# VectorE's part of stage one written out without a loop, and its splits of the expert weights moved inside a step

## The chip, the cores and the metric

The kernel runs on one core of a Trainium2 chip. The time is that of the whole program on the device, in microseconds (us), as the median of several runs; lower is better. Five engines of the core work side by side, each through its own list of instructions, and they meet only at semaphores: TensorE (PE, its weight loads PEld), VectorE (DVE), ScalarE (ACT), GpSimd (POOL) and SyncE (SP), which here issues DMAs.

## What is computed

An image tower with one layer. 128 images are cut into 14 x 14 = 196 patches of 588 numbers each, and every patch is turned into a token of 128 numbers; a class token comes first, so that an image has 197 tokens.

```python
h = _L0_tok_ref(x, W, b, token, pos)                       # patches @ W.T + b, class token, positions
h = h + _L0_attn_ref(_layernorm(h), lambda_real, ...)      # a complex linear recurrence over the 197 tokens, state of 128
h = h + _L0_ffn_ref(_layernorm(h), w_gating, gamma, w1, w2)  # each token to its best of 6 experts
```

The recurrence is `state = lambda_bar * state + B_bar @ u`, read out as `2 * real(C @ state) + D * u`. The expert layer takes for each token the largest of six logits, gives it a gate weight (from the largest and second largest probability), and computes `gate * (gelu(norm(x) @ w1[e]) @ w2[e])`, with 128 to 512 to 128 numbers.

## The kernel before

**Two stages.** Stage one goes over the tokens in order: 49 steps of 4 tokens for all 128 images (`NQ` = 49, `TQ` = 4). It embeds the patches, normalises, runs the recurrence, computes the logits, picks each token's expert and writes the token's row with an indirect DMA into the list of that expert in HBM. Stage two reads the lists back in tiles of 512 rows and runs the expert's two layers on them.

**A step of stage one is spread over three indices.** In step m, PE embeds the tokens of step m (`embed`, L517 and L518, 40 matmuls), turns and feeds those of a = m - 1 (`turned_normal` L575, `inputs` L600 and L605), and reads out those of b = m - 2 (`outputs`, L539 to L542); DVE, ACT and POOL do the rest for a, b and for c = m - 3 (routing). The order of PE within a step is: embed, outputs of the first two tokens, turn, ranks, outputs of the other two, inputs. The outputs of the second token (`rhs_odd`, L539) wait for the first new state, which DVE writes at L1212; the turn waits for ACT's normalised tokens `u_b` (L789), which wait for DVE's `nmr` (L1182), POOL's `rs` (L1345, a power) and DVE's moments (L1157, L1169).

**DVE's order within a step** is written by hand in `step` (from L1042): statistics (L1058, L1157), moments (L1169, L1066), then two rounds of the recurrence (L1203, L1210, L1212). Between these a list `late` is worked off: L1070 `top`, `below`, `nmr`, L1080 `key`, L1086 `key_top`, `chosen`, then `r_shift` (L1096) and `r_scaled`. `r_shift` waits for POOL's power over `rows` (L1345, 128 x 8 elements). Behind the list come the sums for the gate, the low part of `u_t` for PE (`hidden<-u_f`), the places for the lists, and the rows with the logits.

**Loops.** Each engine has its own text of stage one: the first 7 steps written out (`U` = 7), then a loop of 6 passes with 7 steps in each (steps 8 to 49), then steps 50 to 52 written out. The loop's turn is at L1288 for DVE, L639 for PE, L831 for ACT, L1408 for POOL. Before the loop and behind it the step numbers are constants; inside it they are registers.

**The expert weights** are prepared during the loop, one expert a pass. SP loads `w1` and `w2` of expert i (`load_expert`, in the third step of a pass, once `w_low` says that expert i - 1 is done). ACT makes the high parts: `w1_high_part` (L774, L775) behind its step with q = 4, `w2_high_part` (L779) behind that with q = 5. DVE makes the low parts, called splits here, each one subtraction of 128 x 512 numbers with both inputs in SBUF: `w1_low_part` behind its whole step with q = 5, and `w2_low_part` behind that with q = 6, which is the last of the pass. The second raises `w_low`. In the trace they are `w_all<-w_full,w_all` and `w_all<-raw,w_all` (L901).

Of the kernel before, what the change touches and what calls it, by code (L numbers as in the profile page):

```python
# [33 lines left out]
NQ = (SEQ - 1) // TQ  # L34
U = 7
XB = 4
E = 6
# [49 lines left out]
def build(nc, x_main, x_tail, w_main, w_tail, marks, cls, vecs, pos, b_ri, c_hp, c_ph, wg, w1, w2, consts, out):  # L87
    with ExitStack() as ctx:
# [206 lines left out]
        def exists(m):  # L295

            return not isinstance(m, int) or 0 <= m <= NQ
# [48 lines left out]
        def one_expert(i):  # L346

            return bass.ds(i - 1, 1)
# [527 lines left out]
        def _(dve):  # L876
# [23 lines left out]
            def tt(o, x, y, op):  # L900
                return dve.tensor_tensor(o, x, y, op)  # L901
# [87 lines left out]
            def w1_low_part(i):  # L989
                dve.wait_ge(w1_high, i)  # L990
                w = w_all[:, one_expert(i), :, :].rearrange("p o s f -> p (o s) f")
                tt(w[:, 1, :], w1_full[:], w[:, 0, :].bitcast(F32), ALU.subtract)

            def w2_low_part(i):
                dve.wait_ge(w2_high, i)
                w = w_all[:, one_expert(i), :, :].rearrange("p o s f -> p (o s) f")
                tt(w[:, 3, :], raw[:, 1], w[:, 2, :].bitcast(F32), ALU.subtract).then_inc(w_low, 1)
# [41 lines left out]
                dve.tensor_tensor(xn_t[:, 1, :], ps_xt[:], xn_t[:, 0, :].bitcast(F32), ALU.subtract)\  # L1039
                    .then_inc(xtl_ready, 1)  # L1040

            def step(m, q):  # L1042
                a, b, c = m - 1, m - 2, m - 3
                late = []
                looks_ahead = isinstance(m, int) and m == NQ + 1
# [138 lines left out]

                    late += [shift1]
                if exists(c):
                    late += [r_key, r_keytop, r_chosen, r_shift, r_scaled]

                if exists(b):

# [92 lines left out]
                    add_rows(0 if nb == 1 else 1)  # L1283
                    logits()

            for q in range(U):
                step(q + 1, q)
            with dve.Fori(1, NQ // U) as i:  # L1288
                first = i * U
                for q in range(U):  # L1290
                    step(first + (q + 1), q)
                    if q == 5:
                        w1_low_part(i)
                    if q == 6:
                        w2_low_part(i)
            for m in range(NQ + 1, NQ + 4):
                step(m, (m - 1) % U)
            dve.wait_ge(base_ready, NQ + 1)
            dve.tensor_copy(base_i[:], base[0:1, 0, :]).then_inc(ends_ready, 1)

# [291 lines left out]
```

## Time and profile before

| | |
|---|---|
| runs shown | 873.46, 871.4 and 876.55 us; median 873.46 |
| the profiled execution | 872.26 us, its span (first to last instruction) 870.4 us |
| busy, share of the span | PE 94%, PEld 87%, DVE 78%, ACT 53%, POOL 72% |
| mean granted clock of TensorE | 0.976 of full speed |
| stage one, PE's embeds of steps 1 to 49 | 13 to 485 us |
| stage two | from about 507 us to the end |

The page gives the busy time of each engine over the span and in 40 slices; the views behind it give, for a stretch or an engine, the instructions in order of time with the idle time before each and what ended it, and the chain of work that ended last. In that chain, "issue" is time in which the engine waited for nothing that the profile shows, and a name such as DVEq is DVE's sequencer, which runs branches and register work and not the arithmetic.

### The profile page before, as it was taken

The numbers are of one execution on the slowest core, as the hardware profiler recorded it, in microseconds if no ns is written. First come the engines' busy times: TensorE is split into PE (matmuls) and PEld (weight loads), VectorE is DVE, ScalarE is ACT, GpSimd is POOL, SyncE is SP. The second block draws the span as 40 slices with busy tenths as digits, with TensorE's granted clock in tenths as the row PEclk, the third lists the DMA queues.
The fourth block names the chain that finished last, engine by engine and source line by source line (L and its number), as shares of the span: only waits on it lengthen the run. The fifth ranks groups of instructions, "written<-read, shape, count | busy, mean of one in ns | idle before, by whom it ended". The sixth has DMA issues, their size and how long they took to land.

```text
span 870.4 us, 21627 instructions
## 1 busy us (share of the span) xinstructions
PE 819.9 (94%) x6076; PEld 759.8 (87%) x6076; DVE 679.2 (78%) x2995; ACT 465.6 (53%) x1044; POOL 630.6 (72%) x762
## 2 busy tenths in 40 slices
PE   6999999999899899899899879999999999999992
PEld 6899998999899899899899757888888888888881
DVE  4687887887878787778787877887888878878872
ACT  2334343443344334344335337878878878788781
POOL 0168876887787687677688778877787887877663
PEclk7999999999999999999999889999999999999996
DMA  6535445344444444444432244778777878878760
GB/s 213 175 128 187 175 144 180 136 180 159 145 151 180 160 146 141 155 162 173 162 141 83 83 127 128 244 230 310 252 276 263 297 255 284 285 243 303 239 236 8
DMA packets 69130, 164.02 MB, mean 188 GB/s; under 512 B 10380, under 2 KB 44680, under 8 KB 55745
## 3 DMA queue, kind: packets, MB, share of 16 engines
q1 hardware_dynamic: 55398, 136.67, 45.4%
q0 software_dynamic: 12960, 26.26, 9.2%
q10 hardware_dynamic: 704, 0.40, 0.2%
q14 instruction: 50, 0.41, 0.2%
q8 instruction: 18, 0.29, 0.1%
HBM read 77.48 MB, written 28.84 MB: 122 GB/s over the span
## 4 chain that ended last, share of the span: by engine, by line
PE 77%; DVE 9%; issue 6%; POOL 4%; ACT 2%; DMA 1%; SPq 0%; POOLq 0%; DVEq 0%; ACTq 0%
PE ps_h L517 15%; PE ps_oo L653 5%; PE ps_oo L650 5%; PE ps_oo L651 5%; PE ps_oo L539 4%; PE ps_oo L542 4%; PE ps_bu L600 4%; PE ps_oo L541 4%; PE ps_h L518 4%; PE ps_rank L682 3%; PE ps_h L673 3%; PE ps_bu L653 2%; PE ps_ut L575 2%; PE ps_bu L651 2%; PE ps_bu L650 2%
## 5 line engine op out<-in xcount | busy, mean ns | idle before, releaser
L1526 POOL DMA_INDIRECT out<-xm,place_i x208 | 240.3, 1155 | 70.8 <-issue 51.0
L1361 POOL DMA_INDIRECT lists<-rows,dest x197 | 198.5, 1007 | 56.3 <-issue 47.3
L789 ACT ACTIVATE u_b<-h_b,nmr,rs 128x128 f32<-128x128 f32 x197 | 81.2, 482 | 275.3 <-DVE nmr L1182 275.3
L517 PE MATMUL ps_h<-wm,xm 128*128 128x128 f32 x1568 | 209.7, 277 | 6.1 <-DMA wt<-pos 6.1
L517 PEld LDWEIGHTS ps_h<-wm,xm 128*128 128x128 f32 x1568 | 193.6, 194 | 6.3 <-issue 6.3
L1319 DVE TENSOR_TENSOR hidden<-xm,hidden 128x512 fp32r<-128x512 f32 x156 | 103.4, 691 | 59.8 <-ACT xm L863 59.8
L1345 POOL TENSOR_TENSOR rows<-ve,half_t 128x8 f32<-128x8 f32 (+1 forms) x50 | 81.6, 1633 | 4.2
L1345 POOL TENSOR_TENSOR ve<-mv,eps_t 128x4 f32<-128x4 f32 (+1 forms) x100 | 20.1, 201 | 82.9 <-DVE mv L1169 81.9
L518 PE MATMUL ps_h<-wt,xt 81*128 81x128 f32 x392 | 76.2, 275 | 0.0
L653 PE MATMUL ps_oo<-hidden,w_t 128*128 128x512 f32 x176 | 70.0, 398 | 1.1 <-DVE hidden L1319 1.1
L650 PE MATMUL ps_oo<-hidden,w_t 128*128 128x512 f32 x176 | 69.9, 397 | 0.0
L651 PE MATMUL ps_oo<-hidden,w_t 128*128 128x512 f32 x176 | 69.4, 394 | 0.0
L862 ACT ACTIVATE hidden<-ps_bu 128x512 fp32r<-128x512 f32 x104 | 62.9, 605 | 10.1 <-PE ps_bu L653 8.4
L1031 DVE TENSOR_SCALAR h_b<-xm 128x128 f32<-128x128 f32 x208 | 62.7, 367 | 0.0
L518 PEld LDWEIGHTS ps_h<-wt,xt 81*128 81x128 f32 x392 | 60.0, 193 | 0.0
L1308 DVE SCALAR_TENSOR_TENSOR xm<-ps_rank,xm 128x128 f32<-128x128 f32 x208 | 58.2, 342 | 1.9 <-PE ps_rank L682 1.9
L600 PE MATMUL ps_bu<-hidden 128*128 128x256 f32 x392 | 58.7, 292 | 0.7 <-ACT hidden L808 0.7
L1058 DVE BATCH_NORM_STATS2 st<-rows 128x6 f32<-128x128 f32 x197 | 46.9, 280 | 14.5 <-issue 13.2
L852 ACT ACTIVATE u_b<-ps_oo 128x512 f32<-128x512 f32 x52 | 31.1, 599 | 49.0 <-PE ps_oo L653 41.0
L1345 POOL TENSOR_TENSOR rs<-ve,half_t 128x4 f32<-128x4 f32 (+1 forms) x50 | 51.3, 1026 | 3.9
L539 PE MATMUL ps_oo<-rhs_odd,u_f 128*128 128x140 f32 x198 | 41.3, 291 | 12.0 <-DVE states L1212 12.0
L600 PEld LDWEIGHTS ps_bu<-hidden 128*128 128x128 f32 x392 | 49.6, 189 | 0.9 <-ACT hidden L808 0.9
(283 smaller groups left out, 2197.2 us busy)
## 6 DMA issues: line engine op xcount, KB each, us to landing
w_t<-w_all SPq DMA_DIRECT2D x55, 1024.0 KB, 4.9
xm<-x_main SPq DMA_DIRECT2D x49, 1024.0 KB
xm<-lists SPq DMA_DIRECT2D x44, 264.0 KB, 5.7
xt<-x_tail SPq DMA_DIRECT2D x49, 152.0 KB
out<-xm,place_i POOLq DMA_INDIRECT x208
lists<-rows,dest POOLq DMA_INDIRECT x197, 2.3
raw<-w SPq DMA_DIRECT2D x12, 256.0 KB, 3.5
xm<-lists SPq DMA_DIRECT2D x16, 132.0 KB
```

What stands on the lines that cost most here:

```text
L517: pe.matmul(ps_h[:, rows_t], xm[:, XSLOT[q], c, rows_t], wm[:, c, :], start=(c == 0), stop=False)
L518: last = pe.matmul(ps_h[:, rows_t], xt[:, XSLOT[q], rows_t], wt[:, XSLOT[q], :], start=False, stop=True)
L539: pe.matmul(o, u_f[:, own, t * B:(t + 1) * B], rhs_even[:] if even else rhs_odd[:], start=True, stop=False, skip_group_check=True)
L600: pe.matmul(ps_bu[:, c, 0:2 * B].rearrange("p (k b) -> p k b", k=2), bt[:, part, c, w, :], u[:, 0, 1 - w], start=(part == 0 and w == 0), s ...
L650: pe.matmul(out_ap, wh, xh, start=start, stop=False)
L651: pe.matmul(out_ap, wl, xh, start=False, stop=False)
L653: return pe.matmul(out_ap, wh, xl, start=False, stop=stop)
L789: last = act.activation(u_b[:, t, :], h_b[:, XSLOT[slot(q, 1)], t, :], ACT.Identity, bias=nmr1[:, t:t + 1], scale=rs1[:, t:t + 1])
L1319: dve.tensor_tensor(hidden[:, 1, c, :], full[c], hidden[:, 0, c, :].bitcast(F32), ALU.subtract).then_inc(low_done, 1)
L1345: return pool.tensor_tensor(o, x, y, op)
L1361: pool.indirect_dma_start(out=lists, out_offset=bass.IndirectOffsetOnAxis(ap=dest[:, qs, t:t + 1], axis=0), in_=rows[:, qs, t, R_H:R_H + L ...
L1526: pool.indirect_dma_start(out=out, out_offset=bass.IndirectOffsetOnAxis(ap=place_i[:, v, j:j + 1], axis=0), in_=res[:, v, j, :], in_offset ...
```

## The change

DVE's text of stage one becomes one plain sequence of steps 1 to 52 with constant step numbers: the loop of DVE and its turn at L1288 are gone; the loops of PE, ACT, POOL and SP stay as they are. The two splits of an expert keep their steps (q = 5 and q = 6 of a pass, that is steps 13, 14, 20, 21 and so on to 48, 49) and their order among themselves, but are no longer behind the whole step: they stand in the list `late` between `r_chosen` and `r_shift`.

```diff
-            def step(m, q):
+            def step(m, q, weights=None):
...
                 if exists(c):
-                    late += [r_key, r_keytop, r_chosen, r_shift, r_scaled]
+                    late += [r_key, r_keytop, r_chosen, *([weights] if weights else []), r_shift, r_scaled]
...
-            for q in range(U):
-                step(q + 1, q)
-            with dve.Fori(1, NQ // U) as i:
-                first = i * U
-                for q in range(U):
-                    step(first + (q + 1), q)
-                    if q == 5:
-                        w1_low_part(i)
-                    if q == 6:
-                        w2_low_part(i)
-            for m in range(NQ + 1, NQ + 4):
-                step(m, (m - 1) % U)
+            for m in range(1, NQ + 4):
+                i, q = (m - 1) // U, (m - 1) % U
+                if 1 <= i <= E and q == 5:
+                    step(m, q, lambda: w1_low_part(i))
+                elif 1 <= i <= E and q == 6:
+                    step(m, q, lambda: w2_low_part(i))
+                else:
+                    step(m, q)
             dve.wait_ge(base_ready, NQ + 1)
```

## Rows read from the trace of the kernel before

**Rows 1.** Busy time of each engine in three stretches of stage one.

```profile
core 0: us, PE busy (x) PEld busy (x) DVE busy (x) ACT busy (x) POOL busy (x), PEclk, DMA share, GB/s
42.20:135.30 93.10, 93.10 (x850) 92.99 (x850) 76.76 (x441) 37.87 (x103) 70.45 (x96) 1.00 0.47 161
...
213.71:225.87 12.16, 9.81 (x87) 9.41 (x86) 7.99 (x43) 3.51 (x10) 7.07 (x11) 1.00 0.52 170
...
360.00:380.00 20.00, 19.79 (x166) 19.71 (x167) 15.62 (x88) 7.43 (x22) 15.23 (x21) 0.91 0.30 111
```

**Rows 2.** Chain that ended last: start us, us, what; steps 8, 12 and 47.

```profile
87.41 0.95 PE ps_bu L600 x8
...
124.72 0.94 PE ps_bu L600 x8
...
469.77 0.95 PE ps_bu L600 x8
```

**Rows 3.** PE in order of time, first embed of steps 21, 22 and 23.

```profile
start us, us, engine line op out<-in xcount [idle before <-releaser]
203.93 1.06 PE L517 MATMUL ps_h<-wm,xm 128*128 128x128 f32 x8
...
213.71 1.06 PE L517 MATMUL ps_h<-wm,xm 128*128 128x128 f32 x8
...
225.87 0.39 PE L517 MATMUL ps_h<-wm,xm 128*128 128x128 f32 x2
```

**Rows 4.** DVE in order of time, steps 20 to 22, same columns.

```profile
199.07 0.34 DVE L1212 SCALAR_TENSOR_TENSOR states<-states,lam,decayed 128x128 f32<-128x128 f32 x1
199.34 0.17 DVE L901 TENSOR_TENSOR chosen<-key,key_top 128x24 bf16<-128x24 f32 x1
200.48 0.17 DVE L1096 SCALAR_TENSOR_TENSOR rows<-mv,rows 128x4 f32<-128x4 f32 x1 [0.97 <-POOL rows L1345]
...
204.01 0.69 DVE L901 TENSOR_TENSOR w_all<-w_full,w_all 128x512 f32 x1
...
213.68 0.69 DVE L901 TENSOR_TENSOR w_all<-raw,w_all 128x512 f32 x1
217.10 0.49 DVE L1058 BATCH_NORM_STATS2 st<-rows 128x6 f32<-128x128 f32 x2 [2.73 <-issue]
```

**Rows 5.** Sequencers at that turn, by line: ns min/median/max, first to last start us.

```profile
L1288 DVEq COMPARE_BRANCH  x1: 63/63/63, 213.8 to 213.8; - x1
L1288 DVEq FUSED_REGOPS  x1: 63/63/63, 217.0 to 217.0; - x1
...
L1408 POOLq COMPARE_BRANCH  x1: 53/53/53, 211.3 to 211.3; - x1
L1408 POOLq FUSED_REGOPS  x1: 50/50/50, 211.6 to 211.6; - x1
```

**Rows 6.** Waits of DVE over the whole span: total us, times, longest us.

```profile
DVE st L1058 <- issue: 13.2, 5, 2.8
```

**Rows 7.** POOL in order of time, step 20, the power over rows.

```profile
198.80 1.65 POOL L1345 TENSOR_TENSOR rows<-ve,half_t 128x8 f32<-128x8 f32 x1
```

**Rows 8.** ACT in order of time, step 19, the last high part of w1.

```profile
193.56 0.72 ACT L775 ACTIVATE w_all<-raw,vec 128x512 f32 x1
```

**Rows 9.** The chain in step 33 of stage one, a stop at POOL.

```profile
327.02 2.72 issue
```

**Rows 10.** PE in order of time, first embed of steps 34 and 35.

```profile
331.69 1.05 PE L517 MATMUL ps_h<-wm,xm 128*128 128x128 f32 x8
...
341.78 1.06 PE L517 MATMUL ps_h<-wm,xm 128*128 128x128 f32 x8
```

**Rows 11.** DVE in order of time, around the end of the loop.

```profile
490.11 0.69 DVE L901 TENSOR_TENSOR w_all<-raw,w_all 128x512 f32 x1
490.72 0.15 DVE L1003 SCALAR_TENSOR_TENSOR part_key<-base,cst 1x6 f32<-1x6 f32 x1
...
500.55 0.42 DVE L901 TENSOR_TENSOR rows<-ps_oo,h_b 128x256 f32<-128x256 f32 x1 [0.82 <-PE ps_oo L542]
```

**Rows 12.** PE in order of time, first outputs that wait behind the loop.

```profile
494.63 0.84 PE L539 MATMUL ps_oo<-rhs_odd,u_f 128*128 128x140 f32 x2 [3.46 <-DVE states L1212]
```

## The prediction, made before the changed kernel ran

> **What bounds the kernel now.** I read the busy time by stretches first, then the chain that ended last, then the engines in order of time around one turn of the loop. In stage one PE is the bound as long as nothing disturbs it: from 42.20 to 135.30 us it is busy for 93.10 of 93.10 us at full clock [rows 1], and the chain passes through the same PE instruction at 87.41 us (step 8) and at 124.72 us (step 12), so a step takes 37.31 / 4 = 9.33 us [rows 2]. DVE is busy for 76.76 of the 93.10 us in that stretch and is not the bound. Were every step like these, the chain would need 39 x 9.33 = 363.8 us from step 8 to step 47; it needs 469.77 - 87.41 = 382.4 us [rows 2]. So 18.6 us are lost in the loop. The embeds around one turn show where: step 21 takes 213.71 - 203.93 = 9.78 us (0.45 over) and step 22 takes 225.87 - 213.71 = 12.16 us (2.83 over), PE being busy for 9.81 of the 12.16 us [rows 1, 3]. There are five such turns, and one loss of another kind (below).
>
> In DVE's order of time the reason stands plainly. Behind step 20 comes the first split at 204.01 us, so that step 21 starts late on DVE; behind step 21 comes the second at 213.68 us, and the next step's first statistics follow only at 217.10 us, after 2.73 us of idle time for which the profile names no releaser [rows 4]. DVE's sequencer branches at 213.8 us and has its next instruction at 217.0 us, whereas POOL's goes on within 0.3 us of its own branch, at 211.6 us [rows 5]. This stop comes five times in the whole span, 13.2 us in total [rows 6], once for each turn that jumps back; behind the sixth pass, where the loop is left, DVE goes on at once (490.11, then 490.72 us) [rows 11].
>
> **The change, part by part.** *The turn of the loop goes.* The second split takes 0.61 us from its start to the next instruction where nothing else follows [rows 11], so of the 3.42 us from 213.68 to 217.10 [rows 4] 2.81 us are the turn. PE's step 22 is 2.83 us over: of DVE's 3.42 us it has absorbed 0.59, which I take as PE's slack towards DVE. *The splits move.* In step 20 `chosen` starts at 199.34 us and `r_shift` only at 200.48, after 0.97 us of waiting for POOL's power [rows 4], which runs from 198.80 to 200.45 us [rows 7]. A split put between them begins at about 199.45, holds DVE for 0.61 us, and is done 0.36 us before `r_shift` can start. Both steps with a split have this gap once nothing makes DVE late. Nothing that PE waits for stands behind it: the second state (199.07) and `chosen` are ahead, and what is queued behind, `r_shift`, `r_scaled` and the gate, waits for POOL anyway. Cost: 0; with the cover gone, 0.61 us each.
>
> Each split brings its own wait with it, for ACT's high part. That of `w1` ends at 193.56 + 0.72 = 194.28 us [rows 8], five us ahead of the new place; that of `w2` stands one step later for a split one step later. `w_low` rises some 4 us earlier, which lets SP load the next expert sooner; SP's loads of patches stand behind that wait and only gain. No instruction of POOL, PE or ACT moves. That DVE's step numbers become constants saves register work beside a wait; counted at nothing.
>
> *What of the 18.6 us does not come back.* Step 34 lasts 341.78 - 331.69 = 10.09 us, 0.76 over [rows 10], behind a stop of 2.72 us at POOL's sequencer [rows 9] that comes once. The change doesn't touch POOL, so I leave the 0.76 us in; at the other end it doesn't recur and they are gained. One turn cost more than the others, as the granted clock fell to 0.91 in 360 to 380 us [rows 1] right behind PE's pause there; without the pause I count that as back. So 18.6 - 0.76 = 17.8 us come back.
>
> *Behind the loop.* The last pass has no jump, but both splits. The first delays PE by 0.45 us as in step 21, the second keeps DVE for 0.61 us [rows 11], and from there DVE's chain sets the time: PE waits 3.46 us for its states [rows 12]. So 1.06 us more come back. PE's clock is at its lower level behind that pause (0.84 us for two matmuls [rows 12]), and DVE then waits 0.82 us for PE [rows 11]; with a pause of some 2.4 us the clock may stay up. That is worth between 0 and 0.8 us; I take 0, since a pause stays.
>
> *Code in one piece.* The cost of running 42 more written-out steps isn't shown by an instruction of its own. The lower end is 0: steps 4 to 7 are written out already, the first pass of the loop runs through its text once without a jump, and PE loses nothing from 42.20 to 135.30 us, which holds both [rows 1], nor has DVE a stop without releaser other than the five [rows 6]. The upper end is a stop like the turn's, 2.8 us, each time DVE needs new code. I take 0, the nearer rows.
>
> *A rule against the new place.* The rows say that DVE works undisturbed beside POOL's power: the state at 199.07 us, whose two large inputs both lie in SBUF, takes 0.34 us while POOL's power (198.80 to 200.45) is under way [rows 4, 7]. The Trainium skill (SBUF — State Buffer, Who interferes with whom) says that a VectorE instruction with two SBUF inputs and a GpSimd instruction that reads SBUF exclude each other, and that the one that comes second waits for the whole of the first. By that rule the split would start only at 200.45 us and end some 0.6 us behind `r_shift`'s time, which is the first rival below. By the rows it doesn't wait, and I hold to them.
>
> *Sum.* 872.26 us for the profiled execution (870.4 us of span and 1.9 around it), less 17.8 and 1.06, gives 853.4. The median of the runs shown is 873.46, which is 1.2 above the profiled execution; taken from it the same gain gives 854.6. I forecast 854.0.
>
> **The rivals.** *The splits are not hidden.* If each holds up DVE by its 0.61 us in the new place too, a pass loses what it loses to them now: 0.45 and at most 0.61 us, 6 x 1.06 = 6.4, hence 853.4 + 6.4 = 859.8 (this is what the port rule would give). Against it stand the 0.34 us of the state beside the power [rows 4, 7]. Chance 0.09.
>
> *DVE stops for code now and then.* Once or twice in 42 steps, at 2.8 - 0.6 = 2.2 us on PE each, gives 856 to 858. For it: such stops exist, at the turn. Chance 0.05.
>
> *It comes out slower: DVE runs out of code in the written-out steps regularly.* The place is anywhere in steps 8 to 49, the price 2.2 us on PE a stop. The gain of 18.9 us is used up by 9 stops, and from 11 on it is slower by more than the measurement can tell. One stop every third step (14) would give 853.4 + 31 = 884. Against it: none in the steps that are written out now [rows 1, 6]. Chance 0.02.
>
> *Another engine is next at the turn.* PE, ACT and POOL still have their loops. POOL's turn takes 0.3 us [rows 5]; if one of them came late by that at each turn, 5 x 0.3 = 1.5 us, hence 855. Chance 0.03.
>
> *It doesn't do what it says:* the 2.8 us are not the branch but something that the first step of a pass needs, and stay. Then only the splits bring something, 5 x 0.45 + 1.06 = 3.3 us, hence 869. Against it: a sequencer with nothing between its branch and its next instruction [rows 5]. Chance 0.03.
>
> **How the numbers follow.** The forecast has the remaining 0.78. Its own bounds are 853.4 less 0.76 and 0.8, and less 0.9 by which the lowest run shown (871.4) lies below the profiled one: 851; above, 854.6 and two stops or a part of the splits showing: 858.5. That leaves out the splits in full, the slower case and the one without effect, 0.14, and a little at either edge. About 0.5% (4.4 us) is what a measurement of this kernel can tell from no change. Faster by more than that: 0.78 + 0.09 + 0.05 + 0.03 = 0.95; within it: 0.03; slower: 0.02.
>
> **What would show it.** Right: the chain passes L600 every 9.33 us from step 8 to step 47 (364 us, or 364.6 with POOL's stop); PE busy without a gap where the turns were; no idle time "issue" ahead of DVE's statistics; each split between `chosen` and `r_shift`, with some 0.3 us of waiting for POOL left behind it; the granted clock at 1.00 up to about 470 us. Wrong: DVE stops without a releaser in the middle of steps; `r_shift` later than POOL's power by half a us in steps with q = 5 and 6, with PE then waiting for ACT's `u_b` a step later; PE pausing at its own turn.

## The result and the profile after

The changed kernel takes 851.56 us (median of four runs, 851.14 to 852.56); the kernel before takes 872.43 us (four runs, 870.8 to 876.55). The ratio is 0.9753, with an interval of 0.9727 to 0.9779. The forecast was 854.0 us with a range of 851.0 to 858.5: the time lies in the range, 2.4 us below the forecast and 0.6 us above the lower bound.

The profiled execution took 851.14 us, with a span of 849.3 us. First the busy time by engine and the queue that carries instructions, from the page:

```profile
PE 813.3 (96%) x6076; PEld 756.1 (89%) x6076; DVE 676.7 (80%) x2995; ACT 465.5 (55%) x1044; POOL 635.6 (75%) x762
...
q14 instruction: 40, 0.33, 0.1%
```

The same row of the kernel before:

```profile
q14 instruction: 50, 0.41, 0.2%
```

So that queue has 40 packets instead of 50. Ten are gone, two for each of the five jumps. Next, the busy time of each engine by stretches, as in [rows 1]:

```profile
core 0: us, PE busy (x) PEld busy (x) DVE busy (x) ACT busy (x) POOL busy (x), PEclk, DMA share, GB/s
42.20:135.30 93.10, 93.10 (x851) 92.99 (x850) 77.23 (x442) 37.88 (x103) 72.02 (x98) 1.00 0.47 164
...
320.00:340.00 20.00, 19.44 (x177) 19.22 (x177) 17.13 (x94) 7.54 (x21) 16.34 (x23) 1.00 0.48 160
...
360.00:380.00 20.00, 20.00 (x184) 19.98 (x184) 16.62 (x96) 7.54 (x21) 16.12 (x24) 1.00 0.41 148
```

PE is busy without a gap, and at full clock, through the whole loop but for 0.56 us between 320 and 340 us (one pause, at 325.97 us). The chain that ended last, as in [rows 2] and [rows 9], shows the steps and the one stop that is left (start us, us, what):

```profile
84.96 0.94 PE ps_bu L600 x8
...
122.26 0.95 PE ps_bu L600 x8
...
314.75 2.72 issue
...
449.48 0.95 PE ps_bu L600 x8
```

From step 8 to step 47 that is 449.48 - 84.96 = 364.5 us, where [rows 2] have 382.4. Now PE in order of time: the embeds of steps 34 and 35, and the first outputs behind the loop that wait, as in [rows 10] and [rows 12]:

```profile
start us, us, engine line op out<-in xcount [idle before <-releaser]
319.38 1.06 PE L517 MATMUL ps_h<-wm,xm 128*128 128x128 f32 x8
...
329.49 1.06 PE L517 MATMUL ps_h<-wm,xm 128*128 128x128 f32 x8
...
473.27 0.84 PE L539 MATMUL ps_oo<-rhs_odd,u_f 128*128 128x140 f32 x2 [2.85 <-DVE states L1212]
```

Step 34 again lasts 10.11 us, behind the same stop of 2.72 us at POOL. Every other step of the loop takes 9.33 us, those behind the former turns included. DVE in order of time, around the two splits of steps 20 and 21 (as in [rows 4]), and its wait behind the loop (as in [rows 11]):

```profile
193.25 0.34 DVE L1212 SCALAR_TENSOR_TENSOR states<-states,lam,decayed 128x128 f32<-128x128 f32 x1
193.52 0.17 DVE L901 TENSOR_TENSOR chosen<-key,key_top 128x24 bf16<-128x24 f32 x1
193.61 0.68 DVE L901 TENSOR_TENSOR w_all<-w_full,w_all 128x512 fp32r<-128x512 f32 x1
194.66 0.17 DVE L1096 SCALAR_TENSOR_TENSOR rows<-mv,rows 128x4 f32<-128x4 f32 x1 [0.37 <-POOL rows L1341]
...
202.94 0.68 DVE L901 TENSOR_TENSOR w_all<-raw,w_all 128x512 fp32r<-128x512 f32 x1
204.00 0.17 DVE L1096 SCALAR_TENSOR_TENSOR rows<-mv,rows 128x4 f32<-128x4 f32 x1 [0.37 <-POOL rows L1341]
...
479.22 0.42 DVE L901 TENSOR_TENSOR rows<-ps_oo,h_b 128x256 f32<-128x256 f32 x1 [0.74 <-PE ps_oo L542]
```

Both splits stand in the former wait, with 0.37 us of it left. POOL's powers over `rows` at that time (as in [rows 7]):

```profile
192.98 1.64 POOL L1341 TENSOR_TENSOR rows<-ve,half_t 128x8 f32<-128x8 f32 x1
...
202.31 1.65 POOL L1341 TENSOR_TENSOR rows<-ve,half_t 128x8 f32<-128x8 f32 x1
```

Last, the waits of DVE for which the profile names no releaser (total us, times, longest us), where [rows 6] have 13.2 us in five stops:

```profile
DVE decayed L1203 <- issue: 0.6, 3, 0.2
...
DVE scaled L901 <- issue: 0.3, 1, 0.3
...
DVE rows L901 <- issue: 0.2, 1, 0.2
```

Where the 21.1 us of span went (870.4 to 849.3), from PE's first embeds of steps 1, 8 and 49, its first matmul of stage two (L650) and the end:

| stretch | before | after | difference |
|---|---|---|---|
| start to step 8 | 79.34 | 76.89 | 2.45 |
| step 8 to step 49 | 401.02 | 383.17 | 17.85 |
| step 49 to stage two | 27.59 | 26.55 | 1.04 |
| stage two to the end | 362.48 | 362.71 | -0.23 |

### The profile page after: what moved, and what is told of

Read it like the earlier page. It is cut to its first block, busy times and chain, and to the rows that moved or that the text cites. A ratio compares the mean times of both kernels' runs of the same rounds, so it can differ in the third digit from the quotient of the medians.

```text
span 849.3 us, 21475 instructions
## 1 busy us (share of the span) xinstructions
PE 813.3 (96%) x6076; PEld 756.1 (89%) x6076; DVE 676.7 (80%) x2995; ACT 465.5 (55%) x1044; POOL 635.6 (75%) x762
## 3 DMA queue, kind: packets, MB, share of 16 engines
q0 software_dynamic: 12960, 26.26, 9.4%
## 4 chain that ended last, share of the span: by engine, by line
PE 86%; DVE 4%; POOL 4%; issue 3%; DMA 1%; ACT 1%; SPq 0%; POOLq 0%; DVEq 0%; ACTq 0%
PE ps_h L517 20%; PE ps_oo L539 6%; PE ps_bu L600 5%; PE ps_oo L542 5%; PE ps_oo L541 5%; PE ps_h L518 5%; PE ps_oo L653 4%; PE ps_oo L650 4%; PE ps_oo L651 4%; PE ps_ut L575 3%; PE ps_bu L605 3%; PE ps_rank L682 2%; PE ps_h L673 2%; PE ps_bu L653 2%; PE ps_bu L651 2%
## 5 line engine op out<-in xcount | busy, mean ns | idle before, releaser
L650 PE MATMUL ps_oo<-hidden,w_t 128*128 128x512 f32 x176 | 70.0, 398 | 0.0
L1203 DVE SCALAR_TENSOR_TENSOR decayed<-states,lam,ps_bu 128x256 f32<-128x256 f32 x98 | 45.4, 463 | 0.6 <-issue 0.6
```

The source lines that it names most:

```text
L650: pe.matmul(out_ap, wh, xh, start=start, stop=False)
```

## The experiments

The theory at this point: the jump of DVE's loop costs a fixed stop, the splits cost their own time, both add up, and the new place hides the splits. The rivals: the place of the splits brings the gain, or the first step of a pass needs the time with or without a jump.

**1. Written out, splits behind the whole step.** One part alone, as an edit of the changed kernel:

```diff
-                if 1 <= i <= E and q == 5:
-                    step(m, q, lambda: w1_low_part(i))
-                elif 1 <= i <= E and q == 6:
-                    step(m, q, lambda: w2_low_part(i))
-                else:
-                    step(m, q)
+                step(m, q)
+                if 1 <= i <= E and q == 5:
+                    w1_low_part(i)
+                if 1 <= i <= E and q == 6:
+                    w2_low_part(i)
```

> VectorE's steps written out as in the changed kernel, the splits behind the whole step as before. Theory (the splits cost what they were sized at, the turn the rest): the step behind each first split takes 9.78 us instead of 9.33, the one behind the second little or nothing more, and the end of stage one comes 1.06 us later: 851.6 + 6 x 0.45 + 0.6 = 854.9, with 855 to 858 if the second split shows too. No idle time without a releaser ahead of VectorE's statistics. Rival (the splits cost nothing once the turn is gone): 851.6. Rival (the splits were most of it): above 860.

Measured: 855.66 us (855.45 to 858.03), ratio 0.9799 (0.9768 to 0.983). The time is near the 854.9 that were expected, but the loss is not where it was expected. PE in order of time, the first embeds of steps 21 to 23 (same columns as above):

```profile
199.42 1.06 PE L517 MATMUL ps_h<-wm,xm 128*128 128x128 f32 x8
...
208.75 1.06 PE L517 MATMUL ps_h<-wm,xm 128*128 128x128 f32 x8
...
218.45 1.05 PE L517 MATMUL ps_h<-wm,xm 128*128 128x128 f32 x8
```

Behind the first split nothing is lost (9.33 us), behind the second 0.37 (9.70). So PE's slack takes one split and not two in a row (only in the pass with POOL's stop does the step behind the first split, step 35, take 9.56 us). From step 8 to step 49 it needs 385.44 us, 2.27 more than the changed kernel. From step 49 to stage two it needs 26.53 us, no more than the changed kernel's 26.55. The profiled span is 4.3 us longer than that of the changed kernel (853.6 against 849.3 us): beside the 2.27 us, 0.90 lie ahead of step 8 and 1.15 in stage two, at whose end POOL works off its last scatters for 19.10 us behind PE's last matmul, against 16.53. What sets that end isn't shown, and so the fit of the total is partly luck.

**2. The loop kept, splits inside the step.** The other part alone, as an edit of the kernel before (`step` and `late` as in the change):

```diff
+            parts = {5: w1_low_part, 6: w2_low_part}
...
                 for q in range(U):
-                    step(first + (q + 1), q)
-                    if q == 5:
-                        w1_low_part(i)
-                    if q == 6:
-                        w2_low_part(i)
+                    step(first + (q + 1), q, (lambda: parts[q](i)) if q in parts else None)
```

> VectorE's loop of 7 steps a pass kept, the splits in the middle of the step. Theory: five stops of 2.8 us at the turn stay, of which TensorE's slack takes 0.59: 5 x 2.2 = 11 us over the changed kernel, 862.6, up to 865 if the granted clock falls behind a pause; steps behind a first split take 9.33 us. Rival (the stop at the turn comes from the split or its wait right ahead of it): no stop, 852 to 853. Rival (moving the splits brings nothing): 867 to 870.

Measured: 886.37 us (884.71 to 887.71), ratio 1.0147 (1.0116 to 1.0177). This half of the change alone makes the kernel slower. DVE's waits, and its sequencer at the jump of step 21 (as [rows 5]):

```profile
DVE st L1058 <- issue: 27.5, 5, 5.8
```

```profile
L1289 DVEq COMPARE_BRANCH  x1: 63/63/63, 214.8 to 214.8; - x1
L1289 DVEq FUSED_REGOPS  x1: 63/63/63, 220.1 to 220.1; - x1
```

The stop is 5.3 us here, and 5.3 to 5.7 at the five jumps, instead of 3.2. What changed ahead of it stands in SP's order of time, here of this kernel and then of the kernel before:

```profile
210.37 0.36 SPq L360 DMA_DIRECT2D xm<-x_main  x1
...
211.87 0.48 SPq L383 DMA_DIRECT2D raw<-w  x1
```

```profile
208.74 0.36 SPq L360 DMA_DIRECT2D xm<-x_main  x1
...
214.54 0.36 SPq L383 DMA_DIRECT2D raw<-w  x1
```

The moved split raises `w_low` earlier, so SP issues the loads of the next expert (2 x 256 KB) 2.9 us ahead of the jump, close behind the patches (1 MB); in the kernel before it issues them 0.76 us behind the jump at 213.78. The DMA engines are then busy when DVE's sequencer needs code. By stretches (columns as above), from the jump to the packet of instructions, here and in the kernel before:

```profile
214.80:218.20 3.40, 3.40 (x33) 3.40 (x32) 0.09 (x1) 0.00 (x0) 1.38 (x2) 1.00 0.84 269
```

```profile
213.80:215.10 1.30, 1.30 (x14) 1.30 (x13) 0.57 (x1) 0.00 (x0) 1.00 (x2) 1.00 0.38 139
```

The DMA engines are 0.84 busy for 3.4 us, against 0.38 for 1.3. A new theory: the stop is the fetch of the loop's code by DMA, and it lasts as long as other loads are in front of it. And the longer pause of PE is paid twice, as the granted clock falls behind it: 0.53 of full speed here from 150.00 to 157.20 us, behind the first jump, and likewise behind the others.

**3. A loop of 14 steps**, three passes, splits inside the step, so that two jumps are left:

```diff
-            with dve.Fori(1, NQ // U) as i:
-                first = i * U
-                for q in range(U):
+            with dve.Fori(1, 1 + E // 2) as p:
+                for h in range(2):
+                    i = p * 2 + (h - 1)
+                    first = i * U
+                    for q in range(U):
```

> VectorE's loop with 14 steps a pass and 3 passes, splits in the middle of the step. Theory (each jump back costs the same, however long the pass): two stops of some 2.8 us, 2 x 2.2 = 4.4 us over the changed kernel, 856.0. Rival (a longer pass costs more at its turn, or stops in its middle): more than 2.8 us a stop or stops between turns, 858 and above.

Measured: 865.74 us (862.9 to 870.74), ratio 0.9914 (0.9888 to 0.9941). The two stops last 5.51 and 5.40 us, and steps 22 and 36 take 17.21 and 15.72 us. The stops come at the two jumps alone, as expected, but each costs more than expected, and the time misses the 856.0. The rival that a longer pass makes a turn dearer named such a time too; its reason doesn't hold, since the stops are as long as in experiment 2 with half the pass.

**4. The changed kernel with POOL and ACT in loops of 14 steps**, the same edit for their two loops.

> The changed kernel, with 14 steps a pass and 3 passes in the loops of POOL and ACT (they have 7). Theory (what makes a turn slow is the length of the pass, not the engine): POOL's sequencer needs 2.5 to 3.3 us instead of 0.3 us from its branch to its next instruction at both turns, ACT's perhaps too, its pass being shorter; the time stays within 1 us of 851.6, since POOL has four scatters queued when its sequencer branches. Rival (only VectorE's branches are slow): 0.3 us on POOL and ACT. Rival (POOL becomes the bound at the turn): 2 x 2 us more, 855.6.

Measured: 851.15 us (850.29 to 852.55), ratio 0.9742 (0.9712 to 0.9772), no different from the changed kernel. Both turn in 0.3 us, with 304 recorded instructions a pass on POOL and 249 on ACT. That doubling the pass changes nothing says two things: these engines' turns cost the kernel nothing, and not every long loop stops.

**5. The same with 21 steps**, two passes and one jump (one run):

```diff
-            with pool.Fori(1, NQ // U) as i:
+            with pool.Fori(1, 1 + E // 3) as p:
+                for h in range(3):
+                    i = p * 3 + (h - 2)
```

> The changed kernel, with 21 steps a pass and 2 passes in the loops of POOL and ACT, so that POOL's sequencer has some 459 instructions a pass and ACT's 375 (304 and 249 with 14 steps, where both turned in 0.3 us; VectorE's pass of 7 steps had 398 and stopped). Theory (length of the pass): POOL's one turn takes 2.5 to 5.5 us on its sequencer, ACT's stays at 0.3 or joins it; the time within 1 us of 851.6, or up to 3 more where the stop outlasts POOL's queued scatters. Rival (only VectorE's branches are slow): 0.3 us on both.

Measured: 857.57 us. The sequencers of ACT and POOL at that jump:

```profile
L831 ACTq COMPARE_BRANCH  x1: 54/54/54, 270.7 to 270.7; - x1
L831 ACTq FUSED_REGOPS  x1: 68/68/68, 276.6 to 276.6; - x1
```

```profile
L1406 POOLq COMPARE_BRANCH  x1: 45/45/45, 270.6 to 270.6; - x1
L1406 POOLq FUSED_REGOPS  x1: 73/73/73, 276.5 to 276.5; - x1
```

Now both stop, for 5.9 us, with 371 (ACT) and 455 (POOL) instructions a pass, and the DMA engines are 0.88 busy from 270.60 to 276.50 us. So it isn't something that DVE or its step has: the same engines turn in 0.3 us with the shorter text. DVE's pass has 398 instructions. PE loses 1.16 us behind this stop (step 29 takes 10.49 us). In the 5.90 us of the stop POOL is still busy for 3.25 and ACT for 1.04:

```profile
270.60:276.50 5.90, 5.90 (x54) 5.90 (x53) 5.52 (x33) 1.04 (x4) 3.25 (x4) 1.00 0.88 309
```

The time as a whole misses what was expected: it is 6.0 us above the changed kernel. In the profiled span 4.6 of it lie in stage two, at whose end POOL works off its last scatters for 21.65 us behind PE's last matmul, against 16.53 in the changed kernel. Whether the stop has a part in that isn't shown.

**6. The changed kernel with short loops in DVE's text**, three turns with a single increment of a semaphore in each, at three places (one run):

```diff
                 else:
                     step(m, q)
+                if m in (24, 31, 38):
+                    with dve.Fori(0, 3):
+                        dve.sem_inc(dve_passed, 1)
```

> The changed kernel, with an empty loop of three passes, one sequencer instruction each, on VectorE behind steps 24, 31 and 38. Theory (a jump is slow where its target lies far back): six jumps back of 0.2 to 0.4 us each, from the branch to the next instruction, and the steps stay at 9.33 us. Rival (every jump back on VectorE stops it): some 3 us each, and TensorE loses 2 x 3 us less its slack at three places, 860 or more.

Measured: 855.69 us. The sequencer at the first of them:

```profile
L1295 DVEq EVENT_SEMAPHORE  x3: 21/21/21, 236.6 to 237.4; - x3
...
L1295 DVEq COMPARE_BRANCH  x3: 50/56/63, 236.8 to 237.6; - x3
```

Three branches come within 0.8 us, and each jump back has its next instruction 0.2 us later. A jump by itself is cheap on DVE too; what costs is a jump to text that lies far back. The three loops cost PE 0.4 to 0.5 us each (steps 25, 32 and 39 take 9.87, 9.71 and 9.77 us), where none was expected, as each holds DVE for about 1 us. The rest of the 4.1 us above the changed kernel lies elsewhere: in the profiled span 1.1 us ahead of step 8, 0.5 at step 34 and 1.5 in stage two.

**7. The changed kernel with each split done twice**, the second time into a spare tile:

```diff
                 tt(w[:, 1, :], w1_full[:], w[:, 0, :].bitcast(F32), ALU.subtract)
+                tt(spare[:, 0, :], w1_full[:], w[:, 0, :].bitcast(F32), ALU.subtract)
```

> The changed kernel, with each split done twice in its new place, the second time into a spare tile: 0.61 us more work on VectorE in 12 steps. Theory (a split has some 0.37 us of room ahead of r_shift, and TensorE has slack behind that): the wait for POOL's power is gone in these steps, r_shift is 0.24 us late, and TensorE's steps stay within 0.1 us of 9.33; the time is within 1 us of 851.6. Rival (all that goes beyond the room is paid): 12 x 0.24 = 2.9 us, 854.5. Rival (a split is never hidden, its cost only looked small): 12 x 0.61 = 7.3 us, 858.9.

Measured: 850.5 us (850.31 to 851.34), ratio 0.9733 (0.9708 to 0.9759). DVE in order of time in step 20:

```profile
193.99 0.68 DVE L902 TENSOR_TENSOR w_all<-w_full,w_all 128x512 fp32r<-128x512 f32 x1
194.59 0.68 DVE L902 TENSOR_TENSOR spare<-w_full,w_all 128x512 f32<-128x512 f32 x1
195.20 0.18 DVE L1099 SCALAR_TENSOR_TENSOR rows<-mv,rows 128x4 f32<-128x4 f32 x1
```

The second copy uses up the 0.37 us that were left and delays `r_shift` by 0.2 us. No step is longer for it: from step 8 to step 49 it needs 383.24 us against 383.17. The place takes a second split for nothing.

**8. Experiment 2 with the expert's loads a step later in SP's program**, to take them away from the jump:

```diff
-                    if q == 2:
+                    if q == 3:
                         load_expert(i)
```

> VectorE's loop of 7 steps kept and the splits in the middle of the step, as in the run that came out at 886, with one line of SyncE changed: the next expert's weights are loaded one step later in the pass (q = 3 instead of q = 2). Theory (the stop grew from 3.0 to 5.5 us because w_low, raised early by the moved split, lets SyncE put 0.5 MB of weights on the DMA queues right ahead of VectorE's jump, and what VectorE waits for comes behind them): the stops go back to 2.9 to 3.3 us, TensorE loses 2.2 to 2.8 at each turn, and the time is 863 to 867 (with a clock that falls at some turns). Rival (the stop grew because of the splits' place itself, or of VectorE's text): stops of 5.3 to 5.7 us and 884 to 888 again.

Measured: 876.92 us (872.65 to 880.88), ratio 1.0048 (1.0022 to 1.0073). The stops shrink to 3.7 to 4.05 us, which is 1.6 us less than in experiment 2, yet not to the 3.2 of the kernel before, and the time misses what was expected by 10 us. The expectation left out two things. The load of the patches is nearer in front of the jump than in the kernel before, since the splits no longer delay the jump (4.42 us against 5.04 us in step 21). And PE's clock falls behind some of these pauses too; by stretches, behind the third jump:

```profile
289.00:297.00 8.00, 7.26 (x39) 6.89 (x40) 5.57 (x30) 3.52 (x10) 6.40 (x9) 0.57 0.65 210
```

Step 29, which holds that pause, takes 15.10 us; step 15, where the clock stays up behind a stop of 4.05 us, takes 13.03.

**9. The loop kept, only the first split inside the step**, the second behind the last step as before.

```diff
-                    step(first + (q + 1), q)
-                    if q == 5:
-                        w1_low_part(i)
+                    step(first + (q + 1), q, (lambda: w1_low_part(i)) if q == 5 else None)
                     if q == 6:
                         w2_low_part(i)
```

> DVE keeps its loop; only the first split of an expert (w1, q = 5) moves between chosen and r_shift, the second stays behind the last step of the pass, so that it still raises w_low when it did, and the jump stands behind it as before. Theory of the terms (the splits and the turn add up, the turn's stop stays 2.9 to 3.3 us): the steps behind the first split lose their 0.45 us over 9.33, the step behind the turn stays at 12.0 to 12.3 us; 5 x 0.45 + 0.45 behind the loop = 2.7 us less, 870 us. Rival (the stop depends on what else the DMA queues carry, and the branch now comes 0.45 us nearer to the load of the next patches): the stop grows to 3.3 to 3.9 us and takes back all or more of it, 871.5 to 874 us.

Measured: 880.09 us (874.04 to 880.75), ratio 1.0065 (1.0016 to 1.0113). The rival holds, and the median exceeds the 874 that it named. DVE's waits in the profiled execution, the fastest of the four (874.04 us):

```profile
DVE st L1058 <- issue: 17.8, 5, 4.0
```

The 0.45 us behind the first split are gone (step 21 takes 9.33 us), and the stops grow to 3.6 to 4.4 us. Here the expert's loads still come 0.8 us behind the jump, and only the patches' load stands nearer ahead of it (4.61 us in step 21). Its distance alone doesn't order the stops of step 21, though: 4.42, 4.61 and 5.04 us ahead go with stops of 3.85, 4.38 and 3.21 us (experiment 8, this one, the kernel before).

**10. Small loads of the expert's weights**, in experiment 2 and, for comparison, in the kernel before (one run each). 8 of the 128 partitions are loaded, so stage two computes with wrong weights:

```diff
-                sp.dma_start(raw[:, 0], w1[one_expert(i)]...).then_inc(raw_landed, 16)
+                sp.dma_start(raw[0:8, 0], w1[one_expert(i), 0:8]...).then_inc(raw_landed, 16)
```

> The loop kept with both splits inside the step, as in the kernel whose stops took 5.3 to 5.7 us, but the two loads of an expert's weights in the loop bring 8 of the 128 partitions each (16 KB instead of 256 KB); a full load ahead of the loop fills the buffer once, and the results of stage two are those of the wrong weights. The order of all instructions and the time of the issues stay. Theory (the packet that brings the loop's code queues behind the bulk loads issued just ahead of the jump): the stop falls to what the patches' load alone leaves, 3.5 to 4.1 us, and the kernel to about 872 to 877 us. Rival (the stop hangs on the place of the jump or on the text, not on the loads): it stays at 5.3 to 5.7 us, 885 us.

> The kernel before with the same small loads of weights (16 KB instead of 256 KB each, a full load once ahead of the loop; the results of stage two are those of the wrong weights). Its loads are issued 0.8 us behind the jump, and the packet starts 1.1 to 1.4 us behind it. Theory: the packet was hardly behind them, so the stops stay at 2.8 to 3.3 us and the time at 870 to 874 us. Rival: part of the 3 us is these loads too, and the stop falls to 2.0 to 2.5 us, some 3 us in all.

Measured: 877.6 and 868.16 us. DVE's waits in the first of the two:

```profile
DVE st L1062 <- issue: 20.5, 5, 4.2
```

With the order of the instructions as in experiment 2, the stops fall from 5.3 to 5.7 us to 4.0 to 4.2: it is the bytes ahead of the jump that lengthened them. In the kernel before, where these loads come behind the jump, the stops stay (2.8 to 3.15 us).

**11. The kernel before once more** (one run).

> The kernel before once more, unchanged, for a second profile of it. The changed kernel reached step 8 at 76.89 us, the profiled run before at 79.34. If the start varies from run to run whatever the kernel, step 8 begins at 77 to 79 us here, as in the other kernels of this study (77.5 to 77.9), and the five stops at the turn are 2.9 to 3.3 us again. If it were the change that shortens the start, step 8 would begin at about 79.3 us again.

Measured: 873.4 us. Step 8 begins at 78.01 us, where the first profile of the same kernel has 79.34; the other kernels of this study, with and without DVE's loop, have 76.4 to 78.0. The start varies from run to run. So does the loop: 403.65 us from step 8 to step 49, against 401.02, with stops of the same length:

```profile
DVE st L1058 <- issue: 13.5, 5, 2.9
```

The granted clock fell behind two of the turns here, and behind one in the first profile. By stretches, behind the first turn:

```profile
153.20:156.60 3.40, 3.40 (x18) 3.40 (x17) 2.73 (x15) 1.39 (x5) 2.62 (x4) 0.50 0.21 74
```

At 0.50 of full speed, 1.2 GHz, step 15 took 13.91 us in this run and 12.23 in the first.

All jumps of DVE together, as the trace has them: from the jump to the start of the packet on the queue for instructions, and from the jump to the next instruction of the sequencer.

| kernel | jump to packet, us | jump to next instruction, us |
|---|---|---|
| before | 1.07 to 1.35 | 2.94 to 3.25 |
| before again (11) | 1.02 to 1.49 | 2.92 to 3.38 |
| before, small loads (10) | 0.99 to 1.32 | 2.80 to 3.15 |
| first split only (9) | 1.55 to 1.91 | 3.60 to 4.44 |
| loads later (8) | 1.74 to 2.15 | 3.72 to 4.05 |
| loop kept, small loads (10) | 2.00 to 2.11 | 3.97 to 4.21 |
| loop kept (2) | 3.38 to 3.72 | 5.32 to 5.72 |
| fourteen steps (3) | 3.46 to 3.49 | 5.40 to 5.51 |

What follows the packet's start is nearly the same everywhere, 1.8 to 2.1 us (2.5 at two jumps of experiment 9); what differs is the time until it starts. What fills the time behind its start isn't shown.

## Why the prediction was right, and where it was not

**The loop.** "17.8 us come back": 17.85 came back between the two profiles. PE was the bound at 9.33 us a step, the five turns are gone, and POOL's stop stayed, as the prediction left it in (0.78 us over in step 34, where 0.76 were counted). The agreement is that close because both numbers are read against the same execution of the kernel before.

**The term that failed: one execution is not the next.** The prediction put at nothing, without a reason, what its one profiled execution of the kernel before differs in from others. 853.4 were forecast for the profiled execution and 851.14 measured. Of the 2.3 us between them 2.45 lie ahead of step 8, where the change does nothing, and the other stretches differ by 0.2 us together. The prediction made its sum against a single execution whose start was the latest of all that were seen (experiment 11). The same holds of the loop: in the second profile of the kernel before the loop is 20.5 us longer than in the changed kernel and not 17.85, 1.7 us of the difference in step 15, where the clock fell in that run alone. So the gain that the prediction added up, 17.8 + 1.06 = 18.9 us, was too small: the two profiled executions differ by 872.26 - 851.14 = 21.1 us, and the medians by 872.43 - 851.56 = 20.9, where 873.46 - 854.0 = 19.5 were forecast. How the medians' difference divides between the start and the loop isn't shown, as there are two profiles of the kernel before.

That the time still lies in the range is luck in part. The lower bound of 851 was made up of POOL's stop not recurring (0.76 us), the clock staying up behind the loop (0.8) and the spread of the runs. The first two didn't happen; the time came near that bound by what executions differ in.

**The splits in their new place cost nothing.** Right, with 0.37 us left of the wait where 0.36 were predicted. A second copy that outlasts the wait by 0.2 us costs nothing either (experiment 7); the prediction's price for a cover that is gone altogether, 0.61 us each, wasn't tried.

**The splits' price in the old place** holds for the text with the loop alone. The prediction read 0.45 us behind the first split from step 21 of the kernel before; its rival with the splits not hidden, and the expectation of experiment 1, carried that over to the text without the loop. In the written-out text the first costs nothing and the second 0.37 (experiment 1), so that 2.27 us of the loop's 17.85 hang on the new place once the text is in one piece. Why the first split costs less there isn't shown. So that rival, at 6.4 us, was priced too high.

**The turn as a constant of 2.81 us** was the weakest step of the mechanism. It was right for the change, because the change removes the turn whole. As a price of one turn it failed wherever the loop stayed and a split moved (experiments 2, 3, 8, 9 and the first of 10). The prediction got it by taking the split's 0.61 us from 3.42; but the jump is issued while the split runs, and most of the split lay within the stop. And the stop is no constant: it is a fetch by DMA, and waits for what is ahead of it on the DMA engines. The prediction did see that `w_low` rises earlier and that SP then loads sooner, and counted that as harmless, "only gain". Without the jump it is harmless. With the jump, it costs 2.4 us a turn. So the two parts of the change don't add up: one alone is worth -17.5 us (experiment 1, 855.66 against 873.15), the other alone +13.2 (experiment 2), and together they give -20.9.

The Trainium skill (Runtime: NRT & Kernel Launch, Instruction fetch mechanics) says that an engine holds two blocks of 256 instructions, PE four times as many, that a jump to text outside of what is held must fetch it by DMA before it goes on, and that running on in sequence costs nearly nothing. The runs agree in kind: passes of 371 to 793 recorded instructions stop on ACT, POOL and DVE, those of 304 and fewer don't, PE's (595 matmuls and 653 other recorded instructions) doesn't, and the written-out text has 1.1 us of unexplained idle time on DVE in all. In size the match is open: an estimate from the page's figure is that 2 x 256 = 512 are held, and yet passes of 371, 398 and 455 stop. Where between 304 and 371 the limit lies, and whether it is the same on each engine, wasn't tried.

**Code in one piece costs nothing.** Right: the longest idle time of DVE without a releaser is 0.3 us, and PE shows no gap for any. The rivals with stops for code, at 856 and at 884 us, are out, as is the one in which the change doesn't do what it says. The rival of another engine at its turn is out by experiment 4, and by PE's one pause in the loop, at 325.97 us: PE's own turns in the changed kernel stand at 141.32, 206.61, 271.89, 338.06 and 403.24 us.

**Behind the loop.** 1.06 us were predicted from the place of the splits, and 1.04 measured up to stage two (27.59 to 26.55 us). The place brings nearly all of it alone: experiments 2 and 3, which keep a loop and move the splits, need 26.61 us each there, where the kernel before needs 27.59 and 27.45 in its two profiles. With the first split alone moved it is 26.89 (experiment 9). PE's pause before the first outputs, here in experiments 2 and 1, is shorter by half a us where the splits have moved:

```profile
508.20 0.51 PE L539 MATMUL ps_oo<-rhs_odd,u_f 128*128 128x140 f32 x2 [2.90 <-DVE states L1212]
```

```profile
477.25 0.56 PE L539 MATMUL ps_oo<-rhs_odd,u_f 128*128 128x140 f32 x2 [3.40 <-DVE states L1212]
```

The 26.53 us of experiment 1, with the splits behind the step, don't speak against it: its granted clock is at the lower level for 3.4 us behind this pause, and for 6.8 us in the executions named so far. Among those with 3.4 us, experiment 5 with the new place needs 26.26, experiment 1 26.53, and the kernel before with small loads 27.20. So writing the text out brings part of the gain by itself, and the two parts of the change overlap here too. That the clock would be at its lower level behind a pause that stays was right (0.84 us for the two matmuls, as in [rows 12]).

**The rule on ports.** The prediction weighed the Trainium skill (SBUF — State Buffer, Who interferes with whom) against the row and held to the row. The measurement decides for the row: the split of two SBUF inputs begins 0.63 us into POOL's power and takes 0.68 us, as it does alone, and the power takes 1.64 us, as in [rows 7].

## What to carry to other kernels

A loop whose turn shows idle time "issue" on one engine, with nothing between the jump and the next instruction of its sequencer, pays for fetching its text; look at how many instructions a pass has, and either write it out or make the pass short enough to turn in 0.3 us. As long as the jump stays, don't bring bulk loads nearer to it: work that is moved off a path can raise a semaphore earlier, and what that releases can cost more than the move saves. A sum made against one profiled execution carries that execution's luck; a second profile of the same kernel shows how large it is.

## What the runs showed that was not expected

The stop at a jump grew from 3.2 to 5.7 us with the loads ahead of it, at the same text (experiments 2 and 10); that the expert's loads do this is shown by changing their bytes alone, that the patches' load does the rest is argued from experiments 8 and 9, whose stops don't follow its distance, and was not tested by itself. A pause of PE is paid again through its clock, but not each time: behind stops of the same length the clock fell at one turn in one execution of the kernel before and at two in the other. And a stop of 5.9 us on POOL and ACT at once cost PE only 1.2 us at that place, with POOL and ACT still busy for part of it. The kernel as a whole was 6.0 us longer, most of that at its end, and what sets the end isn't shown.
